# Path registers loaded ahead, eight sorted-row buffers, the mean's factor in a matrix, a copy done by a transfer

**Profile.** The page is one execution under the profiler, slowest core; times in us unless marked ns, Lnnn a source line. Parts: engine busy times, 40 slices in busy tenths (PEclk is TensorE's granted clock), DMA queues, the critical chain, the costliest instruction groups (busy, mean ns, idle before and its releaser), DMA issues.

```text
span 4455.4 us, 58459 instructions
## 1 busy us (share of the span) xinstructions
PE 2774.8 (62%) x9670; PEld 1570.7 (35%) x9670; DVE 3618.0 (81%) x10238; ACT 985.5 (22%) x2529; POOL 3204.5 (72%) x2914
## 2 busy tenths in 40 slices
PE   5777777777777760000037777775777775777766
PEld 5555555445555440000013333452333332333322
DVE  6899999899899888662048888797888887888888
ACT  3223333233333222231001111263000022000002
POOL 6677777777777777777778888267777744777770
PEclk8755555555555555555567777897888888888888
DMA  8400000000000005332111111142000023000025
GB/s 261 137 13 13 13 13 13 12 13 13 13 13 13 13 13 164 123 124 56 26 22 24 24 24 24 28 135 79 12 12 12 12 89 149 12 12 12 12 64 172
DMA packets 194920, 221.21 MB, mean 50 GB/s; under 512 B 111661, under 2 KB 169916, under 8 KB 194874
## 3 DMA queue, kind: packets, MB, share of 16 engines
q1 hardware_dynamic: 55706, 167.50, 11.2%
q0 software_dynamic: 87584, 46.82, 6.7%
q10 hardware_dynamic: 51584, 6.41, 0.9%
HBM read 114.29 MB, written 106.23 MB: 49 GB/s over the span
## 4 chain that ended last, share of the span: by engine, by line
POOL 31%; issue 17%; DVE 7%; DMA 4%; ACT 1%; PE 1%; DVEq 1%; POOLq 0%; SPq 0%; ACTq 0%
POOL xg L789 20%; POOL by_dst L777 9%; DMA edge_rows<-by_dst 3%; DVE small L1807 1%; DVE small L1788 1%; POOL xg L796 1%; DMA x<-arena 1%; DVE xs L1745 1%; DVE arena L1821 0%; ACT arena L985 0%; DVE small L1816 0%; ACT at_four L1107 0%; DVE xs L1927 0%; DVE xs L1775 0%; ACT small L996 0%
## 5 line engine op out<-in xcount | busy, mean ns | idle before, releaser
L1286 PE MATMUL psum<-arena 128*128 128x256 f32 (+1 forms) x2928 | 1207.0, 540 | 1100.6 <-DVE arena L1916 1095.4
L789 POOL DMA_INDIRECT xg<-x,at_four x1173 | 1226.3, 1045 | 352.4 <-issue 317.6
L1286 PEld LDWEIGHTS psum<-arena 128*128 128x128 f32 x2928 | 562.9, 240 | 1746.2 <-DVE arena L1916 1744.0
L1914 DVE TENSOR_SCALAR arena<-row_no,keys 128x128 f32<-128x128 f32 x1464 | 418.1, 286 | 445.3 <-ACT arena L1118 235.8
L1916 DVE SCALAR_TENSOR_TENSOR arena<-attr,keys,arena 128x256 f32 (+1 forms) x1464 | 710.8, 486 | 3.3
L1927 DVE TENSOR_TENSOR xs<-xs,psum 128x256 f32 x1470 | 604.1, 411 | 1.7 <-DVE xs L1927 1.1
L777 POOL DMA_INDIRECT by_dst<-edge_rows,at_four x391 | 444.4, 1137 | 131.8 <-issue 118.6
L730 POOL DMA_INDIRECT xg<-in_x_dram,at_four x303 | 312.9, 1033 | 113.6 <-issue 91.2
L1210 PE MATMUL psum<-w_b,arena 32*128 32x160 f32 x784 | 342.3, 536 | 0.0
L1208 PE MATMUL psum<-w_a,arena 128*128 128x160 f32 x784 | 328.7, 521 | 1.2 <-ACT arena L924 1.2
L938 ACT ACTIVATE arena<-arena,one 128x512 bf16<-128x512 bf16 x392 | 250.7, 710 | 139.5 <-DVE arena L1540 139.5
(11 more groups left out here) (213 smaller groups left out, 4711.9 us busy)
## 6 DMA issues: line engine op xcount, KB each, us to landing
x<-arena SPq DMA_DIRECT2D x48, 768.0 KB, 5.7
xg<-x,at_four POOLq DMA_INDIRECT x1173, 2.4
state_even<-arena SPq DMA_DIRECT2D x16, 840.0 KB, 5.7
state_odd<-arena SPq DMA_DIRECT2D x16, 840.0 KB, 7.6
arena<-state_even SPq DMA_DIRECT2D x16, 840.0 KB, 4.4
arena<-state_odd SPq DMA_DIRECT2D x16, 840.0 KB, 7.1
arena<-x SPq DMA_DIRECT2D x16, 768.0 KB, 5.1
x_plain<-arena SPq DMA_DIRECT2D x16, 768.0 KB, 3.2
```

The lines of the kernel that those rows point to most:

```text
L789: nc.gpsimd.indirect_dma_start(xg[m][:, t, :], None, xt[l], bass.IndirectOffsetOnAxis(at_four[m][:, t:t + 1], 0), bounds_check=bound[NT - ...
L1286: nc.tensor.matmul(bank(b, HB * w), picked[b], spread_flat[b][:, 0:HB * w], start=True, stop=True).then_inc(step_out, 1)
L1914: v.tensor_scalar(picked[b], row_no[:, :], keys[:, ds(t, 1), 1], None, ALU.is_equal)
```

**Old kernel.**

| | us |
|---|---|
| median of 3 runs | 4460.71 |
| the profiled execution | 4457.44 |
| its span | 4455.4 |

**Computes.**

```python
x = _layernorm(x + _L0_gnn_ref(...))   # spline convolution with attention, softmax over each row's edges
# L1: only the last of the reference's 5 rounds reaches its result
msg = relu(x[src] + edge_attr);  agg = segment_sum(msg, dst)
h = relu(((1 + eps) * x + agg) @ W1.T + b1);  x = _layernorm(x + relu(h @ W2.T + b2))
# L2: mean over the neighbours
x = _layernorm(x + segment_sum(x[src], dst) / maximum(deg, 1))
# L3
x = _layernorm(x + segment_sum((x * cj)[src], dst) * ci)
```

**Change tried.**

- In `edges(1)` the sorted rows go through eight buffers and eight semaphores instead of four (`load_by_dst` waits for the group eight before instead of four before; GpSimd and ScalarE follow with the same numbers, through a loop helper over eights).
- DVE's path values are held in twelve registers. Four are loaded in the middle of an iteration and four at its end, for the iteration behind it, and two are moved; before, all twelve were loaded at the head of each iteration. The wait for `sent` is split in two per iteration, each for a tile four steps nearer. The path in SBUF is 8 entries longer.
- In `join` the mean matmul's matrix is the identity times -1/32 (`minus_mean`), and its other operand the plain sums, so DVE's small multiply of each chunk goes; in blocks 0 and 1 the factor goes into the subtraction.
- In `nodes(1)` the copy of `xs` to `node_in[s][1]`, from which PE transposes, is no longer DVE's: SP issues it as a transfer, behind the load of `node_in[s][0]` and behind the same wait (on `m_back_used`).
- In blocks 2 and 3 the sum over each node's features (`total`, and in block 3 `add`) is done one chunk further ahead, between the `variance` and the `invert` of the chunk before.

```diff
+        minus_mean = sb("minus_mean", [P, P])
...
-            def load_by_dst(i, m):
-
+            def load_by_dst(i, s, m):
+                r, g = 4 * s + m, 8 * i + 4 * s + m
                 if not (isinstance(i, int) and i == 0):
-                    sp.wait_ge(with_attr, 4 * (i - 1) + m + 1)
-                n = len(quad_tiles(i, m))
-                sp.dma_start(edge_rows[m][:, 0:n, :].rearrange("p t w -> p (t w)"),
-                             by_dst.rearrange("(p t) w -> p (t w)", p=P)[:, ds((4 * i + m) * (G * RW), n * RW)]
-                             ).then_inc(by_dst_in[m], 16)
+                    sp.wait_ge(with_attr, g - 7)
+                n = G - UNUSED if octet_last(i, s, m) else G
+                sp.dma_start(edge_rows[r][:, 0:n, :].rearrange("p t w -> p (t w)"),
+                             by_dst.rearrange("(p t) w -> p (t w)", p=P)[:, ds(g * (G * RW), n * RW)]
+                             ).then_inc(by_dst_in[r], 16)
...
+                        sp.dma_start(node_in[s][1].rearrange("p c w -> p (c w)")[:, 0:n * D],
+                                     xs_flat[:, ds(c * D, n * D)]).then_inc(h_in[s], 16)
...
-                pe.wait_ge(m_h, 2 * i + s + 1)
+                pe.wait_ge(h_in[s], 16 * (i + 1))
...
-                        mean = small[:, s, 5, m * (512 // D):m * (512 // D) + w]
-                        last = nc.tensor.matmul(psum[:, 3 * s + m, 0:w * D], ident[:, :],
-                                                mean.unsqueeze(2).to_broadcast([P, w, D]), start=False, stop=True)
+                        sums = small[:, s, 5, m * (512 // D):m * (512 // D) + w]
+                        last = nc.tensor.matmul(psum[:, 3 * s + m, 0:w * D], minus_mean[:, :],
+                                                sums.unsqueeze(2).to_broadcast([P, w, D]), start=False, stop=True)
...
+            v.tensor_scalar(minus_mean[:, :], ident[:, :], -1.0 / D, None, ALU.mult)
...
-                    c.step(v.tensor_reduce(small_of(s, 5, n), x_of(i, s, n), AX_X, ALU.add))
+                    sums = v.tensor_reduce(small_of(s, 5, n), x_of(i, s, n), AX_X, ALU.add)
                     if l > 1:
-                        c.wait()
-                        v.tensor_scalar(small_of(s, 5, n), small_of(s, 5, n), -1.0 / D, None,
-                                        ALU.mult).then_inc(n_mean, 1)
+                        sums.then_inc(n_mean, 1)
+                    else:
+                        c.step(sums)
 
                 def centre(i, s, n):
-                    if l > 1:
-                        return
-                    c.wait()
-                    c.step(v.tensor_scalar(small_of(s, 5, n), small_of(s, 5, n), 1.0 / D, None, ALU.mult))
                     assert c.n == N_STEPS
                     c.wait()
                     wait(dve, n_done, in_layer(l, i, s) - 1)
-                    v.tensor_tensor(y[s][:, 0:n, :], x_of(i, s, n), wide(small_of(s, 5, n), n),
-                                    ALU.subtract).then_inc(n_centred, 1)
+                    v.scalar_tensor_tensor(out=y[s][:, 0:n, :], in0=wide(small_of(s, 5, n), n), scalar=-1.0 / D,
+                                           in1=x_of(i, s, n), op0=ALU.mult, op1=ALU.add).then_inc(n_centred, 1)
...
-                def mlp_input(i, s, n):
-
-                    wait(dve, m_turned, (2 * i + s - 1) * len(STEPS[0]))
-                    v.tensor_copy(node_in[s][1].rearrange("p c w -> p (c w)")[:, 0:n * D].rearrange(
-                        "p (c w) -> p c w", w=D), x_of(i, s, n)).then_inc(m_h, 1)
...
-                    if not (isinstance(i, int) and 2 * i + s + 2 > CHUNKS):
-                        mlp_input(i + 1, s, TAIL if isinstance(i, int) and i == HALF - 1 else CH)
...
+                def added(i, s, n):
+                    if l == 3:
+                        add(i, s, n)
+                    total(i, s, n)
+
+                def body_joined(i, s, n):
+                    last, next_ = before(i, s), behind(i, s)
+                    if last:
+                        variance(*last)
+                    if next_:
+                        added(*next_)
+                    if last:
+                        invert(*last)
+                        finish(*last)
...
-                def steps_from(at, n):
-                    return nc.values_load_multi_w_load_instructions(
-                        sched[:, ds(at, n)], engines=(mybir.EngineType.DVE,), min_val=0, max_val=PACK * BLOCKS - 1,
-                        skip_runtime_bounds_check_because="the path holds tile + 512 block by construction")[1]
+                path = [nc.vector.alloc_register(f"path_{l}_{n}") for n in range(STEP_UNROLL + 4)]
+
+                def load_path(at, first):
+                    nc.vector.reg_load(path[first:first + 4], sched[:, ds(at, 4)])
+
+                def value(n):
+                    return bass.RuntimeValue.of_register_unchecked(path[n], min_val=0, max_val=PACK * BLOCKS - 1)
...
+                def sent_for(n):
+                    dve.wait_ge(sent_at, (l - 1) * NG + 1 + (tile_of(value(n)) >> 2))
+
+                for first in (0, 4, 8):
+                    load_path(first, first)
                 with dve.Fori(0, NSTEPS // STEP_UNROLL) as i:
-                    values = steps_from(i * STEP_UNROLL, STEP_UNROLL + 4)
-                    dve.wait_ge(sent_at, (l - 1) * NG + 1 + (tile_of(values[-1]) >> 2))
                     for j in range(STEP_UNROLL):
-                        spread_tile(values[4 + j], j % 4)
-                        add_step(values[2 + j], (j + 2) % 4, i * STEP_UNROLL + j)
-                values = steps_from(NSTEPS, 4)
+                        if j % 4 == 0:
+                            sent_for(7 + j)
+                        spread_tile(value(4 + j), j % 4)
+                        add_step(value(2 + j), (j + 2) % 4, i * STEP_UNROLL + j)
+                        if j == 5:
+                            load_path(i * STEP_UNROLL + 12, 4)
+                    for n in (2, 3):
+                        nc.vector.reg_mov(path[n], value(n + 8))
+                    load_path(i * STEP_UNROLL + 16, 8)
                 for j in range(2):
-                    add_step(values[2 + j], (j + 2) % 4, NSTEPS + j)
+                    add_step(value(2 + j), (j + 2) % 4, NSTEPS + j)
```

More of the change, by code:

```diff
@@ L1 @@
 from contextlib import ExitStack
-from itertools import zip_longest
+from itertools import product, zip_longest
 import concourse.bass as bass
@@ L169, in gnn_program @@
         ci = hat[1][:, :, :].rearrange("p t k -> p (t k)")[:, 0:COLS]
-        sched = hat[1][:, :, :].rearrange("p t k -> p (t k)")[0:1, XC:XC + NSTEPS + 8].bitcast(I32)
+        sched = hat[1][:, :, :].rearrange("p t k -> p (t k)")[0:1, XC:XC + NSTEPS + 16].bitcast(I32)
         col_no = attr2[:, :, :].rearrange("p t a -> p (t a)")
-        assert 2 * XC <= TILES * K and XC + NSTEPS + 8 <= TILES * K and XC <= 2 * TILES
+        assert 2 * XC <= TILES * K and XC + NSTEPS + 16 <= TILES * K and XC <= 2 * TILES
         xg = [sb(f"xg{k}", [P, G, D]) for k in range(4)]
@@ L237, in gnn_program @@
         picked = [cut([P]) for _ in range(4)]
-        rank_path = cut([NSTEPS + 8], ARENA - 4 * STEP * D + TILES)
+        rank_path = cut([NSTEPS + 16], ARENA - 4 * STEP * D + TILES)
         scratch = sb("scratch", [P, B, D])
@@ L277, in gnn_program @@
                                            for name in ("rows_in", "row_keys_at", "rows_sent"))
-        by_dst_in = [sem(f"by_dst_in_{m}") for m in range(4)]
+        by_dst_in = [sem(f"by_dst_in_{m}") for m in range(8)]
         from_at, x_at = sem("from_at"), [sem(f"x_at_{m}") for m in range(4)]
@@ L283, in gnn_program @@
         n_steps = [sem(f"n{l}_steps") for l in range(4)]
-        n_in = pair("n_in")
+        n_in, h_in = pair("n_in"), pair("h_in")
         n_expo_in, n_expo_out, n_share, n_scaled = sem("n_expo_in"), sem("n_expo_out"), sem("n_share"), sem("n_scaled")
@@ L290, in gnn_program @@
         n_mean, n_eps = sem("n_mean"), sem("n_eps")
-        m_h, m_turned, m_turned_sb, m_hid, m_hid_sb, m_out, m_out_sb, m_back, m_back_used = (
-            sem("m_h"), sem("m_turned"), sem("m_turned_sb"), sem("m_hid"), sem("m_hid_sb"), sem("m_out"),
+        m_turned, m_turned_sb, m_hid, m_hid_sb, m_out, m_out_sb, m_back, m_back_used = (
+            sem("m_turned"), sem("m_turned_sb"), sem("m_hid"), sem("m_hid_sb"), sem("m_out"),
             sem("m_out_sb"), sem("m_back"), sem("m_back_used"))
@@ L400, in quads, with eights @@
                     body(i, m)
+        def eights(eng, body):
+            for s, m in product(range(2), range(4)):
+                body(0, s, m)
+            with eng.Fori(1, NG // 8 - 1) as i:
+                for s, m in product(range(2), range(4)):
+                    body(i, s, m)
+            for s, m in product(range(2), range(4)):
+                body(NG // 8 - 1, s, m)
+            for m in range(NG % 8):
+                body(NG // 8, 0, m)
         def octets(eng, body, chunks_too=False):
```

(100 more changed lines are left out.)

**Forecast.** DVE was taken to bound edges(1), POOL edges(2) and edges(3), the stores nodes(2) after the change, and the late copy nodes(1). 72 us off and 90 us on gave 18 us on: 4478 us, range 4430 to 4515.

**After the run.** New time over old: 1.0222, so slower.

The changed kernel takes 4561.57 us (median of 4 runs, 4554.15 to 4570.47) against 4462.99 us for the kernel before (4 runs, 4454.24 to 4470.72): a ratio of 1.0222, 95% interval 1.0195 to 1.025. It is 98.6 us slower. The two profiled executions differ by 97.0 us (spans 4552.4 and 4455.4), and the loss lies in one stage, nodes(1); the others together became 29.7 us shorter. The stages are cut here at the same instructions in both traces: an edge stage begins with the first instruction by which DVE prepares it and ends with DVE's last step of the path.

A forecast was written before the change was run, and what follows sets the result against it.

The forecast's parts named there:

- The main cause: nodes(1): the copy comes about 9 us later, so a chunk lasts about 17 us instead of 11, 90 us on over 15 chunks.
- The chunk's two terms: nodes(1): about 6.5 us of transfer, then 10 to 11 us of pipeline from the copy's end to the next chunk's last add.
- The step that failed outright: edges(1): DVE is the bound; loading registers ahead hides about a third of 1.17 us an iteration, 35 us off, possible 38.
- The eight buffers: edges(1): eight row buffers add nothing, because POOL is not waiting for them.
- The smaller terms: Savings: edges(2) and edges(3) an estimated 7 us each from DVE's shorter tail, nodes(2) 13 us, nodes(3) an estimated 10 us.
- The next limit: nodes(2): without the small multiply, 1.39 us a chunk, and the square-root wait, the stores bind; 13 us off.

**Why the prediction was right in its direction and wrong in its size.**

The kernel is slower because in nodes(1) the copy for a chunk is asked for only when the chunk two before is done, and PE, which can do nothing until it lands, waits some 9 us in nearly every chunk. The prediction said 4478 us, 18 us slower: 90 us lost in nodes(1), 72 us won elsewhere. Measured were 98.6 us slower. Between the forecast's 18 us and the 97.0 us between the two traces stand 79 us: 36.6 in nodes(1), 31.4 in edges(1), 9.2 in nodes(3), the rest in small terms.

**The main cause was named, and sized too small.** The prediction said that the copy, asked for only behind the last add of chunk q, lands too late for PE, and that a chunk of nodes(1) would last 17 us instead of 11. nodes(1) grew from 200.2 to 326.8 us, 126.6 us, and a chunk to 19.4 us on average. With the copy given back to DVE alone nodes(1) took 199.8 us and the kernel 4436.96 us, so the loss is that transfer's; with the transfer kept but asked for earlier nodes(1) took 199.0 us and the kernel 4433.52 us, so it is the time of the request and not the transfer. The chunk's two terms were both short. The transfer was taken at 6.5 us; in the chunk shown PE starts 7.26 us behind the last add, 0.64 us until the copy is issued as the second in SP's queue and 6.62 us from there. The pipeline behind it was taken at 10 to 11 us, as in the kernel before, and lasts 12.94 us in that chunk. This is the term that failed: the sum has nothing in it for PE's clock. In the trace PE's granted clock is 0.50 for 5.8 us behind its wait of 9.22 us, where in the kernel before one chunk ran at 1.00 throughout and other stretches of the stage at 0.88 to 1.00; PE's four starts of transposes then stand 3.89, 3.02 and 1.95 us apart. In a chunk of the same trace in which 0.50 lasted 2.8 us, the pipeline took 11.43 us. With half of the time at 0.50 taken off, both chunks come to an estimated 10.0 us, which is what the prediction had put in. No run here holds the clock up while the request stays late, so the clock's part is read from these rows and not tested by a run.

The Trainium skill, in "DMA: Bandwidth & Descriptors", section "Rules for kernel authors", says to issue a transfer early, compute, and wait for it late, so that its fixed cost is overlapped. The runs agree: one transfer of the same bytes by the same queue costs nodes(1) 127 us or nothing, by the wait that stands in front of it.

**The step that failed outright is edges(1).** The prediction took 35 us off, because DVE had 1.17 us without work at the head of each iteration of eight steps, and loading its registers ahead needed to hide only a third of it to come down to POOL's pace. The stage became shorter by only 3.6 us. An iteration takes 9.60 us with the registers loaded ahead and took 9.53 us before; with the loads left out altogether it took 8.75 us. So the loads were moved and not hidden: taking out two that last 0.69 us made the iteration 0.83 us shorter, so DVE's steps did not run on beside them. Two loads of 343 ns in place of one of 849 ns gave back only 0.16 us, which the second gap and the slower steps took again. What the stage won came from its start: the first sum is added 5.8 us sooner from the stage's head, since the first wait asks for a tile four steps nearer (DVE's first step stands 0.64 us behind POOL's first addition now and stood 0.64 us behind its second before), while the walk from there took 2.2 us longer. The eight buffers did next to nothing, as the prediction said: POOL needed 755.7 us from the stage's head where it needed 756.9.

**The smaller terms.** edges(2) and edges(3) were to win 7 us each behind the last group, and won 11.2 and 1.6: close in sum, and that is luck. In both stages DVE ended some 15.7 us behind POOL's last gather before and 11.8 us now, so the tail gave 3.9 us each time; POOL's gathers, which the change leaves alone there, took 7.3 us less in edges(2) and 2.3 us more in edges(3). nodes(2) was to win 13 us and won 9.5. The next limit was named rightly, the store (ACT's square waits 39.7 us for it over the stage, where it waited 10.8), and so was the reason: before, the small multiply took 1.39 us there beside POOL's products, and in nodes(3) it took 0.65 to 0.72 us until POOL's last product ended at 4351.87 and 0.19 us from then on. The Trainium skill, in "SBUF — State Buffer", section "Who interferes with whom", says that DVE and GpSimd share a pair of ports by an exclusive lock; this trace agrees, the multiply having ended at 3665.17, 0.05 us after POOL's product. nodes(3) was to win 10 us and won 0.8. That term stood in the sum without a reason. Behind POOL's last products the chunks now alternate between 7.7 and 9.04 us, and PE's granted clock with them, where they lasted 8.28 and 8.46 us. The windows of the changed kernel over PE's matmuls of two chunks:

```profile
4450.60:4456.00 5.40, 5.34 (x12) 2.20 (x12) 5.17 (x4) 0.33 (x1) 0.00 (x0) 1.00 0.65 187
4458.30:4462.80 4.50, 4.46 (x7) 1.93 (x8) 4.27 (x3) 0.34 (x1) 0.00 (x0) 0.62 0.66 188
```

The first six matmuls of the second chunk took 4.53 us instead of 2.84, DVE then waited 1.26 us for ACT's square, and the time that the earlier total had freed was gone. In the kernel before, PE's first six matmuls took 4.53 and 2.84 us by turns as well, but DVE's longer chunk covered them, so the clock cost nothing there. Why the clock falls was not tried.

Taken together the parts outside nodes(1) were forecast at 72 us; with DVE's copy put back they gave 24 us.

**What to carry to other kernels.**

Before work is handed from an engine to a transfer, put its request on the timeline: find the wait that stands in front of it in its queue, and ask what its landing releases. A transfer whose request waits for the end of a chunk and whose landing starts the work that ends the next chunk puts its whole latency into every chunk, and freeing the busiest engine does not pay while a second loop (here the store that releases the square) has the same length: nodes(1) took 199.8 us with the copy on DVE and 199.0 us with it on an early transfer. A load into registers in the queue that also issues the work was paid here where it stood, and eight registers an iteration instead of twelve did not make the iteration shorter; loading less often was not tried.

**What the runs showed of the hardware that was not expected.**

- PE's clock makes a wait dearer than it is: behind a wait of 9.22 us PE was granted 0.50 (1.2 GHz) for the first 5.8 us of work in one chunk, and one step of four stages took 3.89 us instead of 1.95; behind a wait of 8.96 us it was 2.8 us in another.
- A register load from SBUF in DVE's queue lasts 343 ns for four registers and 849 ns for twelve, and leaving out two loads of four registers took 0.83 us off an iteration, so none of their time ran beside DVE's work.
- A copy of 768 KB within SBUF by transfer released PE 6.62 us behind its issue when it stood behind a load of the same size, and 4.55 us when it stood ahead of that load; DVE's own copy of the same data took 3.07 us at most.
